# New orders for the begin, the loop and the end of each engine in a three-layer decoder kernel

## The chip, the core and the metric

The kernel runs on one core of a Trainium2 chip. The metric is the time of one execution on the device in microseconds (us), as the median of several runs. Engines are named as the profile does: PE (TensorE, matmuls and turns, that is transposes), DVE (VectorE), ACT (ScalarE), POOL (GpSimd) and SP (SyncE, which here only issues transfers).

## What is computed

32 sequences of 256 tokens with 512 features pass three layers, each with a residual and a layer norm behind it. The inner parts, cut from the reference:

```python
# layer 1: a gated recurrence, in the log domain
f_pre = x @ W_f.T + b_f;  i_pre = x @ W_i.T + b_i;  h_pre = x @ W_h.T + b_h
diff = softplus(-f_pre) - softplus(-i_pre)
log_h = scan(-softplus(diff), -softplus(-diff) + log_g(h_pre))
x = layernorm(x + exp(log_h))
# layer 2: attention of 8 heads against ctx, with a decay from gates
ig, fg = cat(x, ctx, ctx) @ igate_w.T + igate_b, ... @ fgate_w.T + fgate_b
D = exp(log_D - max(log_D))          # log_D from ig and the cumulated log_sigmoid(fg), lower triangle
C = (q @ k.T) / 8 * D
h = (C / (max(|sum(C)|, exp(-max(log_D))) + 1e-6)) @ v, normalised per head
x = layernorm(x + h * norm_w)
# layer 3
x = layernorm(x + x @ (W + up_aux @ lora_up @ lora_down @ down_aux).T + b)
```

## The kernel before

**Tiles and stages.** Two sequences make a pair of 512 tokens (4 tiles of 128); there are 16 pairs. Layer 1 is called a-work, layer 2 b-work, layer 3 f-work. A step `step(q)` does the b-work of pair q, the a-work of pair q+1 (with x turned, and the first of four chunks of 128 features, for pair q+2) and the f-work of pair q-1. `run_steps` (L343) runs steps 0 and 1, a loop over steps 2 to 13, steps 14 and 15, and `last_step(15)`, which is the f-work of pair 15. Products are made of fp16 halves (hi and lo), three matmuls each, so each operand that PE turns is split: ACT copies the hi half out of the PSUM bank, DVE subtracts to get the lo half.

**Order.** Each engine has its own hand-written sequence of calls in its own `step`, and waits on semaphores. An instruction that waits holds back all that stands behind it on its engine. PSUM has eight banks: 0 to 2 hold the products of a-work, X (3 and 4) takes turns and attention scores in the order of `X_ORDER`, Y (5) takes gates and the spread maximum, Z (6 and 7) takes the attention values (`att`) and f-work.

**Begin.** PE turns the three weights first (`prep_mixer`, L483: 12 groups of four 128x128 turns, alternating between banks 3 and 4), then x (`a_turn_x`, L543), and then starts the products of pair 0 (`a_product`, L555 to 557). ACT copies w_hi (L1106), loads its exp/log table (L1117), waits for the biases (`bias_set`), then copies xT_hi (L953) and starts the exponentials (`a_exp` L961/963, `a_soft` L972 to 977). DVE makes w_lo (L1327) and then waits for all small transfers together (`small_loaded`) before it makes the negated biases (L1342 to 1344), the sum of two gate rows (L1346, of which the turned gate weights are made) and xT_lo (L1366). SP issues everything: W_f, x, W_i, W_h, then the three biases (bias_in, elements of 4 bytes), gate rows, LoRA parts, gate biases and ffn_b (L433 to 444), and then ctx and more.

**In a step.** For each half (one sequence) PE makes scores in four groups of two heads (`b_scores`, L666 to 671), spreads the row maximum (L655); ACT makes the decay (L1032/1034), POOL masks it (L1861), DVE multiplies (weights, L1498) and PE forms the values (L690 to 692) in Z. `take_out(q, half, u)` (ACT, L1045) empties Z after four heads, and the next four heads' values wait for it. f-work runs among these: `f_last` (PE, L730 to 733) into Z, `f_take` (ACT, L1089) out of Z into y3, statistics and `f_shift3` (DVE, L1595 to 1607), and `f_out` (ACT, L1095), the last layer norm on four tiles. POOL scales and adds the head norm of a pair (L1877, L1884). In step 0, which has no f-work, `prep_last` prepares the weights of layer 3 (PE, the splits on ACT and DVE) at the places of `f_turn_x2`, and `b_max_back` (L642), which DVE's floor (L1488) waits for, stands behind the fourth.

**End.** Step 15 has b-work and the f-work of pair 14, but no a-work. `last_step` then normalises layer 2 of pair 15 (`apply2`, L1081), turns it (L711) and runs its f-work.

## Time and profile before

| what | us |
|---|---|
| median of 3 runs (lowest to highest) | 1332.42 (1332.02 to 1335.11) |
| profiled execution, its own time | 1334.0 |
| span of its profile | 1332.0 |
| PE busy in the span | 1232.7 (93%) |
| DVE busy | 1068.7 (80%) |
| ACT busy | 1038.7 (78%) |
| POOL busy | 387.8 (29%) |

Busy time is what an engine spent in instructions. A share of the whole span says little here, since begin, loop and end have different limits; the rows below cut the span into these stages. The granted clock is the share of full speed (2.4 GHz) at which PE was allowed to run: 1.00 is full speed, 0.50 is the lower level, 1.2 GHz. A time in brackets behind an instruction is the idle time of its engine just before it, with what ended that.

### The profile page before, as it was taken

To read this page: it belongs to the slowest core of one execution; us is meant where nothing else is said; L and a number is where in the kernel's file an instruction comes from. 1 tells how busy PE (TensorE), PEld (TensorE's weight loads), DVE (VectorE), ACT (ScalarE), POOL (GpSimd) and SP (SyncE) were. 2 spreads that over 40 slices of the span, in tenths; PEclk is the share of its full clock that TensorE was granted. 3 is DMA by queue.
4 is the path that set the end of the run, shared out by engine and by line. 5 is a ranking of instruction groups with operands and counts; after the bars stand their busy time and mean duration, and the time that the engine had idled before them with its cause. 6 is when DMAs were issued, how large, how long until landed. Compare 5 with 4: busy or idle time off the path is not lost. (4 is left out here: it accounts for less than half of the span.)

```text
span 1332.0 us, 25918 instructions
## 1 busy us (share of the span) xinstructions
PE 1232.7 (93%) x8400; PEld 765.1 (57%) x8400; DVE 1068.7 (80%) x2865; ACT 1038.7 (78%) x2201; POOL 387.8 (29%) x434
## 2 busy tenths in 40 slices
PE   4969799999999999999999999999999999997765
PEld 3435466666565656666565656666565656556452
DVE  3554888979798888979798888979798988978554
ACT  3665788897978898898979798897979898884434
POOL 3111332333332342332323332422332322421220
PEclk7989999999999999999999999999999999996677
DMA  6210111203012121203012121203011120201000
GB/s 203 71 64 1 48 48 36 93 1 99 28 47 79 47 79 47 79 0 118 8 47 79 47 79 47 79 5 121 0 61 65 47 79 16 80 16 48 1 32 32
DMA packets 65506, 72.52 MB, mean 54 GB/s; under 512 B 5828, under 2 KB 38596, under 8 KB 65467
## 3 DMA queue, kind: packets, MB, share of 16 engines
q1 hardware_dynamic: 65466, 72.03, 16.2%
q8 instruction: 21, 0.34, 0.1%
q14 instruction: 19, 0.15, 0.0%
HBM read 55.24 MB, written 16.78 MB: 54 GB/s over the span
## 5 line engine op out<-in xcount | busy, mean ns | idle before, releaser
L555 PE MATMUL bank<-xT_hi,w_hi 128*128 128x512 f16 x768 | 293.6, 382 | 9.4 <-DVE cand L1389 8.6
L1861 POOL TENSOR_SCALAR_AFFINE_SELECT dec<-dec 128x256 f32<-128x256 f32 x256 | 126.8, 519 | 588.7 <-ACT dec L1034 588.6
L556 PE MATMUL bank<-xT_lo,w_hi 128*128 128x512 f16 x768 | 292.8, 381 | 0.0
L557 PE MATMUL bank<-xT_hi,w_lo 128*128 128x512 f16 x768 | 292.5, 381 | 0.0
L1498 DVE SCALAR_TENSOR_TENSOR wts<-bank,dec 128x384 f32<-128x384 f32 x256 | 134.5, 548 | 56.1 <-PE bank L671 49.5
L1032 ACT ACTIVATE dec<-bank,a_tok 128x256 f32<-128x256 f32 x256 | 120.9, 472 | 41.6 <-PE bank L655 39.7
L555 PEld LDWEIGHTS bank<-xT_hi,w_hi 128*128 128x128 f16 x768 | 80.8, 105 | 87.3 <-issue 17.3
L974 ACT ACTIVATE soft<-soft 128x512 f32<-128x512 f32 x192 | 119.6, 630 | 12.9 <-DVE soft L1371 8.9
L557 PEld LDWEIGHTS bank<-xT_hi,w_lo 128*128 128x128 f16 x768 | 75.4, 98 | 92.1 <-issue 2.2
L1850 POOL TENSOR_TENSOR fgate<-splus 128x512 f32<-128x512 f32 x64 | 81.7, 1276 | 149.2 <-DVE splus L1392 149.2
L1877 POOL TENSOR_TENSOR hn<-hn,normw_bc 128x1024 f32<-128x1024 f32 x31 | 75.1, 2423 | 157.5 <-DVE hn L1551 157.5
L1392 DVE SCALAR_TENSOR_TENSOR splus<-bank,bias_in,soft 128x512 f32<-128x512 f32 x128 | 94.9, 741 | 27.9 <-ACT soft L974 27.1
L690 PE MATMUL bank<-ctx_v,wts 128*128 128x65 f32 x512 | 101.9, 282 | 7.6 <-ACT att L1045 7.1
L556 PEld LDWEIGHTS bank<-xT_lo,w_hi 128*128 128x128 f16 x768 | 75.5, 98 | 56.9 <-issue 1.1
L691 PE MATMUL bank<-ctx_v,wts 128*128 128x65 f32 x512 | 101.9, 282 | 0.0
L692 PE MATMUL bank<-ctx_v,wts 128*128 128x65 f32 x512 | 101.9, 282 | 0.0
L731 PE MATMUL bank<-w_hi,x2T_hi 128*128 128x512 f16 x256 | 98.9, 386 | 0.0
L732 PE MATMUL bank<-w_lo,x2T_hi 128*128 128x512 f16 x256 | 98.3, 384 | 0.0
L733 PE MATMUL bank<-w_hi,x2T_lo 128*128 128x512 f16 x256 | 98.1, 383 | 0.0
L1034 ACT ACTIVATE dec<-bank,a_tok 128x128 f32<-128x128 f32 x256 | 94.9, 371 | 0.0
L690 PEld LDWEIGHTS bank<-ctx_v,wts 128*128 128x128 f32 x512 | 81.1, 197 | 17.8 <-ACT att L1045 7.6
L1407 DVE TENSOR_TENSOR_SCAN hid<-fgate,neg_in 128x256 f32<-128x256 f32 x128 | 82.9, 689 | 2.2
(185 smaller groups left out, 2893.0 us busy)
## 6 DMA issues: line engine op xcount, KB each, us to landing
x_in<-in_x_dram SPq DMA_DIRECT2D x16, 1024.0 KB, 6.4
x_res<-in_x_dram SPq DMA_DIRECT2D x16, 1024.0 KB, 7.2
ctx_v<-in_ctx_dram SPq DMA_DIRECT2D x64, 256.0 KB, 3.3
out_dram<-y SPq DMA_DIRECT2D x15, 1024.0 KB, 5.9
x<-in_L_attn_W_f_dram SPq DMA_DIRECT2D x1, 1024.0 KB, 5.4
y<-in_L_attn_W_i_dram SPq DMA_DIRECT2D x1, 1024.0 KB, 9.8
hid<-in_L_attn_W_h_dram SPq DMA_DIRECT2D x1, 1024.0 KB, 12.4
y<-in_L_ffn_W_dram SPq DMA_DIRECT2D x1, 1024.0 KB, 8.6
```

The costliest lines, as they stand in the source:

```text
L555: pe.matmul(to[:, :], hi, xT_hi[:, part, :], start=(part == 0), stop=False)
L556: pe.matmul(to[:, :], hi, xT_lo[:, part, :], start=False, stop=False)
L557: mm = pe.matmul(to[:, :], lo, xT_hi[:, part, :], start=False, stop=(part == CH - 1))
L690: pe.matmul(Z[0][:, col], wts[:, h, 0:P], ctx_v[:, 2 * b, h // 2, own], start=True, stop=True)
L691: pe.matmul(Z[1][:, col], wts[:, h, P:SEQ], ctx_v[:, 2 * b, h // 2, own], start=True, stop=False)
L692: mm = pe.matmul(Z[1][:, col], wts[:, h, SEQ:KQ], ctx_v[:, 2 * b + 1, h // 2, own], start=False, stop=True)
L731: pe.matmul(to[:, :], hi, w_hi[:, 3, part, :], start=False, stop=False)
L732: pe.matmul(to[:, :], hi, w_lo[:, 3, part, :], start=False, stop=False)
L974: nc.scalar.activation(to, to, ACT.Ln, bias=1.0).then_inc(ln_ready, 1)
L1032: nc.scalar.activation(dec[:, h, 0:SEQ], Y[:, n * SEQ:(n + 1) * SEQ], ACT.Exp, bias=a_tok[:, 0, row:row + 1])
L1498: V.scalar_tensor_tensor(out=wts[:, h, :], in0=src[:, 0:KQ], scalar=QK_SCALE, in1=dec[:, h, :], op0=ALU.mult, op1=ALU.mult).then_inc(free, 1)
L1861: last = G.affine_select(out=diag, in_=diag, compare_op=ALU.is_ge, fill=0.0, base=0, pattern=[[0, 2], [1, P]], channel_multiplier=-1)
```

## The change

No instruction of the computation is dropped or added; their order, some banks and one issuing queue change.

- **Begin.** Each engine gets a `begin()` with an order of its own. Turns go round five banks (3 to 7, `PREP`). x of pair 0 is turned behind W_f; W_i and W_h are turned between the products. On ACT the table load comes first, then the three bias transfers, which ACT's queue now issues, under a semaphore of their own (`bias_loaded`). DVE makes the biases behind the first xT_lo; the gate-row sum (`prep_rows`) still waits for all small transfers, and stands between the w_lo of W_h. PE's `prep_gates` waits for it ahead of the product (pair 0, chunk 1, f, part 2). SP issues the small transfers in two interleaved halves, and x of pair 1 and W_ffn ahead of ctx.
- **Steps.** PE, ACT, DVE and POOL get new orders of the same calls. PE: more `f_last` between scores(1,0) and scores(1,1); `b_max_back` ahead of the fourth `f_turn_x2` (or `prep_last`). ACT: the second `f_take` behind `b_decay(0, 2)`, and in steps 0 to 14 `f_out` ahead of `take_out(1, 0)`.
- **End.** Step 15 and `last_step` become one `end(15)` with an order of its own (`X_END` for the X banks). The f-work of pair 14 starts earlier on PE. On ACT `f_out(14)` moves from ahead of `take_out(1, 0)` to behind the splits of pair 15's first half. DVE's head norm and statistics of pair 14 stand between the splits of ctx and x1. Two of the last turns (`yT`) come two products earlier.

Cut to its core, SP's begin, DVE's biases and gate rows, and PE's begin:

```diff
+            def begin():
+                load_weights(0, W_f)
+                load_x_in(0)
+                load_weights(1, W_i)
+                load_weights(2, W_h)
+                load_small(0)
+                load_small(1)
+                load_rows()
+                load_x_res(0)
+                load_x_in_when(1, CH)
+                load_ffn_weights()
+                load_ctx(0, 1)
+                load_ctx(0, 0)
+                load_x_in_when(2, 2 * CH)
...
+            def prep_biases():
+                dve.wait_ge(bias_loaded, 16 * 3)
...
+            def prep_rows():
+                dve.wait_ge(small_loaded, 16 * (len(SMALL_DMAS) + PARTS))
...
+                prep_turn(2, 3)
+                prep_gates()
+                a_product(0, 1, 0, 2, None, True)
+                a_product(0, 0, 2, 1, None, True)
+                a_product(0, 0, 2, 2, None, True)
+                a_product(0, 0, 2, 3, None, True)
```

ACT's step, where f_out goes ahead of the third `take_out`, and ACT's end:

```diff
+                if f and a:
+                    f_out(q - 1)
+                if turn:
+                    a_exp(q + 2, 0, 1)
+                    a_soft(q + 2, 0, 1)
+                b_take_out(q, 1, 0)
...
                 b_take_out(q, 1, 1)
...
+                f_rstd3(q - 1, steps_f)
+                b_head_rstd(q, 1, steps_e)
+                rstd2_of(q, 0, steps_e)
                 apply2(q, 0)
...
+                f_split_x2_of(0, 3, xb)
+                f_out(q - 1)
+                rstd2_of(q, 1, steps_e)
```

**PE, start of the program.** x2, y3 and hid hold W_f, W_i and W_h as loaded. Before:

```order
L483 MATMUL bank<-ident,x 128x128 x16
L483 MATMUL bank<-ident,y 128x128 x16
L483 MATMUL bank<-ident,hid 128x128 x16
L543 MATMUL bank<-ident,x_in 128x128 x16
L555 MATMUL bank<-xT_hi,w_hi 128x512
L556 MATMUL bank<-xT_lo,w_hi 128x512
L557 MATMUL bank<-xT_hi,w_lo 128x512
```

After (L510 is a weight's turn, L519 a turn of x, L601 to 603 a product):

```order
L510 MATMUL bank<-ident,x 128x128 x16
L519 MATMUL bank<-ident,x_in 128x128 x12
L601 MATMUL bank<-xT_hi,w_hi 128x512
L602 MATMUL bank<-xT_lo,w_hi 128x512
L603 MATMUL bank<-xT_hi,w_lo 128x512
L519 MATMUL bank<-ident,x_in 128x128 x4
L510 MATMUL bank<-ident,y 128x128 x8
```

The first product moved from behind 64 turns to behind 28, and the turns of W_i and W_h now stand between products.

**ACT, second half of a loop step**, at `take_out(1, 0)`. Before:

```order
L1043 REGISTER_ALU
L1045 ACTIVATE att<-bank 128x260 x2
L1095 ACTIVATE y<-y,shift,rstd 128x512 x4
L963 ACTIVATE soft<-bank,neg_bi 128x512
L971 REGISTER_ALU
L972 ACTIVATE soft<-soft 128x512
L974 ACTIVATE soft<-soft 128x512
```

After (L1305 is f_out, L1255 take_out):

```order
L1305 ACTIVATE y<-y,shift,rstd 128x512 x4
L1173 ACTIVATE soft<-bank,neg_bi 128x512
L1181 REGISTER_ALU
L1182 ACTIVATE soft<-soft 128x512
L1184 ACTIVATE soft<-soft 128x512
L1253 REGISTER_ALU
L1255 ACTIVATE att<-bank 128x260 x2
```

take_out(1, 0) moved behind f_out and behind three soft instructions of the next pair's i gate, which had followed it.

**ACT, the end**, from the last norm of pair 14 to the turned x2 of pair 15. Before:

```order
L1095 ACTIVATE y<-y,shift,rstd 128x512 x4
L1045 ACTIVATE att<-bank 128x260 x4
L994 ACTIVATE s_rstd<-s_var,eps 128x16
L996 ACTIVATE s_rstd<-s_rstd 128x16
L994 ACTIVATE rstd<-mv,eps 128x2
L996 ACTIVATE rstd<-rstd 128x2
L1081 ACTIVATE x<-x,shift,rstd 128x512 x2
L1064 ACTIVATE x2T_hi<-bank 128x256 x4
```

After (L1255 take_out, L1291 apply2, L1274 the splits, L1305 f_out):

```order
L1255 ACTIVATE att<-bank 128x260 x4
L1204 ACTIVATE rstd<-mv,eps 128x4
L1206 ACTIVATE rstd<-rstd 128x4
L1204 ACTIVATE s_rstd<-s_var,eps 128x16
L1206 ACTIVATE s_rstd<-s_rstd 128x16
L1204 ACTIVATE rstd<-mv,eps 128x2
L1206 ACTIVATE rstd<-rstd 128x2
L1291 ACTIVATE x<-x,shift,rstd 128x512 x2
L1274 ACTIVATE x2T_hi<-bank 128x256 x4
L1305 ACTIVATE y<-y,shift,rstd 128x512 x4
```

f_out moved from ahead of both take_outs to behind the splits of the first half.

## Rows read from the trace of the kernel before

**Rows 1.** Stages: from:to, length, busy per engine, granted clock, DMA share, GB/s

```profile
0.00:102.12 102.12, 71.48 (x319) 37.73 (x320) 47.51 (x79) 53.75 (x88) 23.66 (x40) 0.85 0.35 110
102.12:182.85 80.73, 71.38 (x500) 45.62 (x499) 57.41 (x156) 55.78 (x118) 18.94 (x24) 0.97 0.09 28
480.72:554.69 73.97, 73.29 (x520) 45.65 (x519) 64.82 (x177) 63.70 (x136) 23.51 (x25) 1.00 0.17 56
1149.90:1226.29 76.39, 67.11 (x447) 45.30 (x446) 62.45 (x169) 55.57 (x122) 21.48 (x24) 0.86 0.13 44
1226.29:1296.15 69.86, 51.04 (x338) 35.14 (x336) 37.93 (x104) 30.35 (x74) 18.05 (x21) 0.74 0.05 19
1296.15:1332.00 35.85, 17.16 (x68) 7.76 (x68) 17.54 (x53) 14.28 (x32) 0.00 (x0) 0.69 0.08 29
```

**Rows 2.** Waits of PE, begin and step 0: total, times, longest

```profile
PE bank L543 <- DVE xT_lo L1366: 11.9, 2, 6.9
PE bank L555 <- DVE cand L1389: 8.6, 3, 4.6
```

**Rows 3.** ACT's instructions in the begin: start, duration

```profile
7.53 0.60 ACT L1106 ACTIVATE w_hi<-bank 128x512 f16<-128x512 f32 x1 [5.43 <-PE bank L483]
...
21.33 1.28 ACT L1117 ACT_TABLE_LOAD   x1
29.58 1.09 ACT L953 ACTIVATE xT_hi<-bank 128x512 f16<-128x512 f32 x2 [6.97 <-DVE bias_gap L1344]
...
36.42 0.69 ACT L963 ACTIVATE soft<-bank,neg_bf 128x512 f32<-128x512 f32 x1 [2.87 <-PE bank L557]
...
41.60 0.69 ACT L961 ACTIVATE soft<-bank,neg_bh 128x512 f32<-128x512 f32 x1 [0.58 <-PE bank L557]
```

**Rows 4.** DVE's instructions in the begin

```profile
29.10 0.17 DVE L1342 TENSOR_SCALAR neg_bf<-bias_in 128x4 f32<-128x4 f32 x1 [7.06 <-DMA att<-in_L_ffn_b_dram]
...
29.46 0.67 DVE L1346 TENSOR_TENSOR wts<-wts 16x512 f32<-16x512 f32 x1
```

**Rows 5.** SP's queue: when and how long it issues the small transfers

```profile
3.44 2.08 SPq L441 DMA_DIRECT2D bias_in<-in_L_attn_b_f_dram  x1
...
8.09 2.58 SPq L441 DMA_DIRECT2D bias_in<-in_L_attn_b_h_dram  x1
...
20.41 0.87 SPq L444 DMA_DIRECT2D att<-in_L_ffn_b_dram  x3
```

**Rows 6.** Busy time while pair 0's exponentials run

```profile
41.60:97.10 55.50, 43.25 (x204) 20.13 (x204) 34.25 (x56) 37.47 (x64) 7.29 (x6) 0.96 0.11 37
```

**Rows 7.** DVE in step 0, its floor

```profile
133.03 0.25 DVE L1488 TENSOR_TENSOR floor<-decay_cum,bank 128x16 f32<-128x16 f32 x2 [5.52 <-PE bank L642]
```

**Rows 8.** Waits of PE in eleven loop steps, 269.34 to 1087.09

```profile
PE bank L666 <- DVE wts L1498: 5.2, 11, 0.5
PE bank L580 <- DMA ctx_v<-in_ctx_dram: 2.5, 6, 0.6
```

**Rows 9.** ACT in one loop step: take_out(1, 0), then f_out

```profile
540.25 0.65 ACT L1045 ACTIVATE att<-bank 128x260 f32<-128x260 f32 x2
541.69 2.93 ACT L1095 ACTIVATE y<-y,shift,rstd 128x512 f32<-128x512 f32 x4 [0.79 <-DVE shift L1607]
```

**Rows 10.** PE in the same step: the values behind take_out(1, 0)

```profile
545.86 0.33 PE L690 MATMUL bank<-ctx_v,wts 128*128 128x65 f32 x2
```

**Rows 11.** Waits of PE from 1149.9 to the end

```profile
PE bank L711 <- ACT x L1081: 8.2, 1, 8.2
PE bank L690 <- ACT att L1045: 7.1, 3, 6.7
```

**Rows 12.** ACT in the end

```profile
1285.95 2.93 ACT L1095 ACTIVATE y<-y,shift,rstd 128x512 f32<-128x512 f32 x4 [4.42 <-DVE shift L1607]
```

**Rows 13.** DVE in the end

```profile
1283.71 2.20 DVE L1607 SCALAR_TENSOR_TENSOR shift<-mv,rstd 128x4 f32<-128x4 f32 x1
```

**Rows 14.** PE in the end

```profile
1289.47 0.69 PE L690 MATMUL bank<-ctx_v,wts 128*128 128x65 f32 x2 [6.68 <-ACT att L1045]
```

More of the change, by code:

```diff
@@ L335, in x_step, with run_steps @@
             before = start + (first if q > 0 else 0) + inner * max(min(q, PAIRS - 2) - 1, 0)
-            before += (last if q > PAIRS - 2 else 0) + (end if q > PAIRS - 1 else 0)
-            return XBank(x_uses(*stages(q)) if q < PAIRS else X_LAST, before)
-        PREP_LAST = 3 * CH + 4
-        X_BANK_0 = XBank(X_START, 0)
-        X_BANK_1 = XBank([("xT", c) for c in range(CH)] + [("hT", t) for t in range(TILES)], len(X_START) // 2)
-        def run_steps(eng, step, last_step):
+            before += last if q > PAIRS - 2 else 0
+            return XBank(x_uses(*stages(q)) if q < PAIRS - 1 else X_END, before)
+        PREP = (bank[3], bank[4], bank[5], bank[6], bank[7])
+        PREP_X = CH
+        PREP_W = (0, 2 * CH, 3 * CH)
+        PREP_GATES = 4 * CH
+        PREP_LAST = PREP_GATES + 4
+        X_BANK_0 = XBank(X_FIRST, 0)
+        def run_steps(eng, begin, step, end):
+            begin()
             step(0)
@@ L348, in run_steps @@
                 step(j)
-            for q in (PAIRS - 2, PAIRS - 1):
-                step(q)
-            last_step(PAIRS - 1)
+            step(PAIRS - 2)
+            end(PAIRS - 1)
         def stages(q):
@@ L457, in _ @@
                 step(j)
-            for q in range(PAIRS - 3, PAIRS):
-                step(q)
-            store_last()
+            step(PAIRS - 3)
+            step(PAIRS - 2)
+            end(PAIRS - 1)
             sp.wait_ge(stored, 16 * (PAIRS - 1))
@@ L551, in a_product @@
                     pe.wait_ge(emptied, q * CH + c)
-                if c == 0 and n == 0:
+                if first:
+                    if c == 0:
+                        pe.wait_ge(prep_free, (PREP_X if n == 0 else PREP_W[n]) + part + 1)
+                elif c == 0 and n == 0:
                     x_emptied(xb, "xT", part)
@@ L559, in a_product @@
                     mm.then_inc(ready, 1)
-            def a_products(q, c, n, xb, first=False):
-                for part in range(CH):
-                    a_product(q, c, n, part, xb, first)
             def a_turn_hidden(q, t, xb):
@@ L944, in _ @@
+                f_last(q, 2, 0, xb)
+                f_last(q, 2, 1, xb)
+                f_last(q, 2, 2, xb)
+                f_last(q, 2, 3, xb)
+                f_last(q, 3, 0, xb)
+                f_last(q, 3, 1, xb)
+                f_last(q, 3, 2, xb)
+                f_last(q, 3, 3, xb)
+            run_steps(pe, begin, step, end)
         @block.scalar
         def _(act):
+            act.preload_act_table_set("natural_log_exp_and_others")
+            for n, b in enumerate((b_f, b_i, b_h)):
+                with nc.allow_non_contiguous_dma(reason="small weights, once"):
+                    act.dma_start(bias_in[:, n, :], b.rearrange("(c p) -> p c", p=P)).then_inc(bias_loaded, 16)
@@ L1250, in step @@
                     a_soft(q + 2, 0, 1)
+                b_take_out(q, 1, 0)
+                if f and not a:
+                    f_out(q - 1)
+                if turn:
                     a_exp(q + 2, 0, 2)
```

1078 lines of the change are left out of this document (707 added, 371 removed), and 4 rows, old and new, of the table X_END.

## The prediction

> **What bounds the kernel now.** I read the stages first [rows 1], then PE's waits in each, then the instructions around the longest of them. A loop step takes 73.97 us of which PE works 73.29 at full clock: in the middle of the program PE is the bound, and nothing but PE's own 0.7 us can be won there. There are 13 such steps (1 to 13). The first 102.12 us, up to the first copy of turned ctx, hold only 71.48 us of PE work, and part of that at the lower clock level (granted 0.85 on the mean). Step 0 (80.73 us, PE 71.38), step 14 (76.39, PE 67.11) and the last 105.7 us (69.86 + 35.85, PE 51.04 + 17.16, granted 0.74 and 0.69) are likewise not full. So about 31 us of PE idleness lie in the begin, 9 in step 0, 9 in step 14 and 38 in the end. The change must earn its time there; the loop can at best stand still.
>
> **The begin.** In order of time: ACT has w_hi at work from 7.53 us on, loads its second table at 21.33 (1.28 us), and then waits 6.97 us for the biases before xT_hi at 29.58 [rows 3]. The biases are made at 29.10 after 7.06 us of waiting, and what DVE waited for is ffn_b, the last small transfer, which SP issued at 20.41, not the biases themselves [rows 4, 5]. PE waits 11.9 us in its turns of x for the xT_lo that this holds up [rows 2]. So the first exponential stands at 36.42 and the third, of the h gate, at 41.60 [rows 3]. From there to 97.10 ACT is busy 37.47 of 55.50 us, PE 43.25, DVE 34.25 [rows 6]: none is full, they wait for one another, PE 8.6 us of it for cand [rows 2].
>
> The change takes x ahead of W_i and W_h and frees the biases from the other small transfers. The first product can start when 28 turns and the first splits are done, an estimate of 13 to 16 us: w_hi from 7.53 (or up to 2.3 us later, below) and 5 copies of 0.60 us bring xT_hi, and DVE and the biases follow by 1 to 3 us. The first exponential is then at 19 to 23 instead of 36.42. But not all of these 15 us stay. The gate-row sum still waits for every small transfer. SP issues ffn_b up to 7.7 us earlier (three issues of at most 2.58 are gone from its queue), but the transfers land by their own pace, so I take 28 to 29 us as before, with 26 as the other bound [rows 4, 5]. PE's prep_gates waits for that sum in the middle of the products, and behind it stand one f product of chunk 1 and the last three h products of chunk 0. A matmul of this stage takes 43.25/204 = 0.21 us on the mean [rows 6], a product of three 0.64. Four products stand behind the wait up to the end of chunk 0's h, 2.5 us, twice that at the lower clock level; with its start at 29 the exponential of h comes at about 34 instead of 41.60, 8 us earlier, with ACT having done the f and i parts of chunk 0 and W_h's copies under that wait.
>
> From 34 on ACT has the same 37.47 us of work left, so it could end at 72, and PE, which has done some 14 products, 9 of its 43.25 us, by then, at 68. The old order took 18 us more than ACT's work [rows 6]; the new one interleaves chunks, and I leave it 3 to 8 us of waits. The stage then ends between 76 and 82, plus what x apply costs as before: against 102.12 a gain of 17 to 28, of which I take **-23**. What is late next is ACT, 37.47 us of work behind a start set by the gate rows.
>
> The three bias transfers now go ahead of everything on ACT, behind its table load. Their issue took SP 2.08 to 2.58 us each [rows 5], so at most 7.7 us on ACT, behind a table load of 1.28 [rows 3] that starts near 0.8: ACT is free by 9.8 instead of being idle until 7.53. Cost 0 to 2.3 us on the first copy, hidden by the wait for the gate rows at 28; I take 0.
> The Trainium skill, page "DMA: Bandwidth & Descriptors", section "Issuing engines are not separate DMA queues", says that transfers started by different engines share the same 16 DMA engines and interleave, and that a second issuing engine saves only issue time, usually small. By that rule moving the biases alone brings nothing but those issue times, and the small transfers end as late as before; by the rows the same is true of the gate rows, and the gain comes from the biases' own semaphore.
>
> **Step 0.** DVE's floor waits 5.52 us for max_back [rows 7], which moves ahead of one of four preparations of layer 3's weights. One of four equal parts is 1.4 us of that wait, and the splits that are queued behind it on DVE come earlier. **-2** (0 to -4).
>
> **Steps 1 to 13.** PE waits 5.2 us for weights in eleven steps, at most 0.5 each, and 2.5 us for ctx in six of them [rows 8], 0.7 us a step. With five f_last instead of two ahead of scores(1,1) the first should go. Against it, take_out(1,0) now stands behind f_out (2.93 us) and an i-gate chain on ACT. Before, take_out ran at 540.25 and the values that need its banks at 545.86, so 5.0 us were free [rows 9, 10]; in the new order values(1,4) also stands later on PE, behind scores(1,3). New waits of 0.5 us or so at values(0,0), which needs the second f_take, are possible. I take -0.3 a step, **-4** in 13 steps, with -10 (all 0.7 gone) and +8 (0.6 a step new) as bounds.
>
> **Step 14.** 9 us of idleness, and a reordering that was not made for it alone: **-2** (-5 to +2).
>
> **The end.** Here one chain costs most. DVE's shift of pair 14 starts at 1283.71 and takes 2.20 us, ACT's f_out waits 4.42 us for it and then takes 2.93 us, take_out(1,0) is queued behind it, and PE waits 6.68 us before the values at 1289.47 [rows 12 to 14]; what follows runs partly below full clock, the granted clock of this stage being 0.74 [rows 1]. In the new order f_out stands behind the splits of the first half, where ACT has nothing else until the second norm. Its 2.93 us are hidden by PE's 8.2 us wait for apply2 and what follows [rows 11]; if that cover fails they come back whole. I count 6.7 for the wait, and 2.5 for the clock and the shift beside the weights. The f-work of pair 14 fills earlier idleness, 3 products of 0.64 us: 2. Head norm and statistics of pair 14 ahead of the splits cost about 1, a POOL add that DVE now waits for before it splits. In the tail two turns come two products earlier, 1.3 us. 6.7 + 2.5 + 2 - 1 + 1.3 is about **-11**, between -17 and -2.
>
> **Sum.** -23 - 2 - 4 - 2 - 11 = -42 us, against the span of 1332.0: 1290. The profiled execution took 1334.0 and the median of the runs is 1332.42, so the span stands for the median within half a us.
>
> **The rivals.**
> *The loop gains too (12%).* If PE's waits all go in the loop (-9) and begin and end reach their upper bounds in part (-28, -15), the sum is -56 and the time about 1276. For it: PE has no other wait in the loop. Against it: two of its orders put more on one bank.
> *The begin gains half (20%).* If products queue behind prep_gates until 29 and PE then works at the lower clock level, as it did in part of the old begin (0.85), the begin gives 12, and new waits of 0.5 us a step in the loop cost 6: -12 - 2 + 6 - 2 - 11 is -21, 1311.
> *The change does not do what it says (9%).* Were the first ctx or W_ffn late, since they now stand behind x of pair 1, what the begin wins would be given back as a wait in step 0: -6 net there, -11 in the end, 1315.
> *Slower (4%).* f_out ahead of take_out(1,0). If shift comes so late in the step that f_out starts after the 5 us that are free [rows 9, 10], PE's values wait for f_out's remainder plus the i-gate chain of three instructions, up to 3.5 us a step, 13 times 3.5 = 46 us, and the gains of 42 are gone: 1336. It decides from 42/13 = 3.2 us a step. For it: f_out had already waited 0.79 us for the shift in the old place. Against it: DVE makes the shift earlier or as early, and the chain is short.
>
> **How the numbers follow.** The forecast has 55%, between 1280 and 1300 by its own bounds. The range 1270 to 1312 takes in the loop's gain and the half begin and leaves out the other two and their edges. 0.3% of 1332 is 4 us, about what a measurement of this kernel can tell from no change. Only the slower rival ends above 1336, and a nought needs both begin and end to fail: faster 92%, same 4%, slower 4%.
>
> **What would show it.** First exponential near 20 and the h gate's first near 34, and the first ctx copy at 76 to 82: the begin. An idle PE ahead of prep_gates' turn: the gate rows. Loop steps of 73.5 to 74: the loop; a wait of the values for ACT's take_out there would be the slower rival. No wait of some 6 us ahead of the last values: the end. The prediction fails if the stage before the first ctx copy stays above 90, or a loop step passes 75.

## The result and the profile after

| | before | after |
|---|---|---|
| median of 4 runs each, us | 1332.62 (1332.02 to 1335.11) | 1268.99 (1268.60 to 1271.38) |
| ratio of after to before, 95% interval | | 0.952 [0.950, 0.953] |
| span of the profiled execution, us | 1332.0 | 1267.0 |
| granted clock over the span | 0.958 | 0.979 |

The change wins 64 us. The prediction was 1290 with a range from 1270 to 1312: the sign was right, the size a third too small, and the time lies 1 us below the range.

These are the stages of after, cut where [rows 1] cuts them: at the first ctx copy of each step, and at the last value product. Columns: from:to, length, then busy time of PE, PEld, DVE, ACT, POOL, the granted clock, DMA share, GB/s.

```profile
0.00:75.24 75.24, 61.89 (x321) 33.75 (x322) 44.04 (x79) 51.61 (x87) 20.35 (x36) 1.00 0.43 136
75.24:157.13 81.89, 73.19 (x499) 45.20 (x498) 57.07 (x156) 55.45 (x119) 22.41 (x28) 0.94 0.13 40
449.54:522.76 73.22, 72.76 (x520) 45.36 (x519) 64.16 (x179) 63.69 (x136) 22.24 (x25) 1.00 0.18 57
1108.02:1181.57 73.55, 63.37 (x447) 41.46 (x446) 60.22 (x172) 56.01 (x125) 21.00 (x24) 0.91 0.14 45
1181.57:1232.60 51.03, 42.92 (x338) 30.22 (x336) 33.16 (x97) 26.43 (x66) 15.50 (x21) 0.86 0.02 7
1232.60:1267.00 34.40, 17.03 (x71) 7.86 (x70) 18.38 (x59) 17.52 (x38) 2.33 (x1) 0.76 0.16 61
```

Set against [rows 1]:

| stage | before | after | gain | predicted |
|---|---|---|---|---|
| begin | 102.12 | 75.24 | 26.9 | 23 |
| step 0 | 80.73 | 81.89 | -1.2 | 2 |
| steps 1 to 13 | 967.05 | 950.89 | 16.2 | 4 |
| step 14 | 76.39 | 73.55 | 2.8 | 2 |
| step 15 and tail | 105.71 | 85.43 | 20.3 | 11 |
| sum | 1332.0 | 1267.0 | 65.0 | 42 |

Two terms are far off: the loop by 12 us and the end by 9.

**The begin.** ACT's bias issues (ACTq is its queue), its copies and exponentials, and DVE's biases and gate-row sum, to be held against [rows 3 to 5]:

```profile
0.85 0.50 ACTq L1154 DMA_DIRECT2D bias_in<-in_L_attn_b_f_dram  x1
...
7.96 0.60 ACT L1316 ACTIVATE w_hi<-bank 128x512 f16<-128x512 f32 x1 [5.87 <-PE bank L510]
...
13.21 0.49 DVE L1650 TENSOR_SCALAR neg_bf<-bias_in 128x4 f32<-128x4 f32 x1 [0.51 <-DMA bias_in<-in_L_attn_b_h_dram]
...
17.76 0.69 ACT L1173 ACTIVATE soft<-bank,neg_bf 128x512 f32<-128x512 f32 x1 [0.65 <-PE bank L603]
...
25.25 0.68 DVE L1657 TENSOR_TENSOR wts<-wts 16x512 f32<-16x512 f32 x1 [4.10 <-DMA att<-in_L_ffn_b_dram]
...
29.24 0.72 ACT L1192 ACTIVATE fgate<-fgate,bias_gap 128x512 f32<-128x512 f32 x1 [4.41 <-POOL fgate L2252]
29.87 0.67 ACT L1171 ACTIVATE soft<-bank,neg_bh 128x512 f32<-128x512 f32 x1
```

The first exponential stands at 17.76 instead of 36.42, that of the h gate at 29.87 instead of 41.60. DVE waits 0.51 us for the biases where it had waited 7.06. The gate rows come at 25.25 instead of 29.46, and still hold PE up. Before, PE stood idle from 25 to 30 us and had the lower clock level from 15 to 30; in after it does neither. The first 30 us, before and then after (the column behind POOL's is the granted clock):

```profile
0.00:30.00 30.00, 12.68 (x56) 9.59 (x56) 9.10 (x18) 10.07 (x15) 11.72 (x29) 0.73 0.62 190
```

```profile
0.00:30.00 30.00, 20.98 (x121) 14.63 (x122) 13.00 (x25) 14.70 (x25) 12.97 (x30) 1.00 0.76 239
```

These are waits of PE in begin and step 0 (total, times, longest): 1.8 us for the gate rows, 2.2 for cand instead of 8.6 [rows 2], and in step 0 a new one, 5.2 for ACT's decay:

```profile
PE bank L697 <- ACT dec L1244: 5.2, 3, 3.3
PE bank L601 <- DVE cand L1702: 2.2, 2, 1.8
PE bank L527 <- DVE wts L1657: 1.8, 1, 1.8
```

**The loop.** Eleven steps of before, and the same eleven of after, columns as above:

```profile
251.64:1069.58 817.94, 807.77 (x5701) 502.15 (x5700) 715.09 (x1948) 701.30 (x1496) 258.53 (x275) 1.00 0.17 57
```

```profile
224.56:1028.41 803.85, 800.13 (x5700) 499.07 (x5700) 703.55 (x1948) 700.49 (x1497) 244.53 (x275) 1.00 0.18 58
```

Same instructions, same clock, 14.1 us less. Of it only 6.5 us is idleness of PE (10.2 before, 3.7 after); the other 7.6 left PE's *busy* time. Measured from the start of one group of matmuls to the start of the next, the eight groups of scores began some 1.7 us a step later than the matmuls ahead of them took before, and 0.8 in after (an estimate from the timelines of these eleven steps). Of these 0.9 us a step the waits listed in [rows 8] hold 0.5. DVE lost 11.5 us of busy time and POOL 14.0, also without an instruction less; 8 of DVE's come from one small instruction a step (0.87 us to 0.15, see one_more_flast). In ACT's second half of a step, f_out (L1305) now runs ahead of the i gate and take_out(1, 0) (L1255), and DVE makes the shift (L1920) ahead of the head norm (L1862), where it had stood behind it:

```profile
433.19 0.99 DVE L1811 SCALAR_TENSOR_TENSOR wts<-bank,dec 128x384 f32<-128x384 f32 x2
434.10 0.15 DVE L1920 SCALAR_TENSOR_TENSOR shift<-mv,rstd 128x4 f32<-128x4 f32 x1
434.37 1.22 DVE L1862 TENSOR_TENSOR hn<-att,s_mean 128x1024 f32<-128x1024 f32 x1
...
435.67 2.92 ACT L1305 ACTIVATE y<-y,shift,rstd 128x512 f32<-128x512 f32 x4
438.49 0.67 ACT L1173 ACTIVATE soft<-bank,neg_bi 128x512 f32<-128x512 f32 x1
...
440.39 0.65 ACT L1255 ACTIVATE att<-bank 128x260 f32<-128x260 f32 x2
```

PE's order moved too: it ends the values that take_out(1, 0) empties at 439.11, after f_out, and needs the banks again at 441.37, so 2.3 us lie between. In the step of [rows 9, 10] these values ended at 540.12 and the next began at 545.86.

**The end.** The wait of 6.68 us ahead of the last values [rows 14] is 0.21. f_out of pair 14 runs at 1243.85, in the tail, and its shift takes 0.32 us instead of 2.20 [rows 12, 13]:

```profile
1229.98 0.44 PE L732 MATMUL bank<-ctx_v,wts 128*128 128x65 f32 x2 [0.21 <-ACT att L1255]
...
1234.63 0.32 DVE L1920 SCALAR_TENSOR_TENSOR shift<-mv,rstd 128x4 f32<-128x4 f32 x1
...
1243.85 2.92 ACT L1305 ACTIVATE y<-y,shift,rstd 128x512 f32<-128x512 f32 x4
```

The granted clock of step 15 rose too, from 0.74 to 0.86.

### The profile page after: what moved, and what is told of

It reads as the page before. It is cut to its first block and busy times, and to the rows that moved or that the text cites. A ratio compares the mean times of both kernels' runs of the same rounds, so it can differ in the third digit from the quotient of the medians.

```text
span 1267.0 us, 25939 instructions
## 1 busy us (share of the span) xinstructions
PE 1204.1 (95%) x8400; PEld 748.2 (59%) x8400; DVE 1044.8 (82%) x2865; ACT 1035.0 (82%) x2200; POOL 370.7 (29%) x434
## 5 line engine op out<-in xcount | busy, mean ns | idle before, releaser
L601 PE MATMUL bank<-xT_hi,w_hi 128*128 128x512 f16 x768 | 292.7, 381 | 4.8 <-DVE cand L1702 2.2
L2263 POOL TENSOR_SCALAR_AFFINE_SELECT dec<-dec 128x256 f32<-128x256 f32 x256 | 110.2, 454 | 515.6 <-ACT dec L1244 515.5
L601 PEld LDWEIGHTS bank<-xT_hi,w_hi 128*128 128x128 f16 x768 | 80.6, 105 | 71.4 <-DVE splus L1705 7.6
L2252 POOL TENSOR_TENSOR fgate<-splus 128x512 f32<-128x512 f32 x64 | 81.7, 1276 | 105.3 <-DVE splus L1705 105.3
L733 PE MATMUL bank<-ctx_v,wts 128*128 128x65 f32 x512 | 100.0, 277 | 0.0
L734 PE MATMUL bank<-ctx_v,wts 128*128 128x65 f32 x512 | 99.9, 277 | 0.0
L732 PE MATMUL bank<-ctx_v,wts 128*128 128x65 f32 x512 | 95.3, 268 | 0.2 <-ACT att L1255 0.2
L732 PEld LDWEIGHTS bank<-ctx_v,wts 128*128 128x128 f32 x512 | 82.6, 193 | 12.2 <-ACT att L1255 0.5
```

Source lines behind the costliest of these rows:

```text
L601: pe.matmul(to[:, :], hi, xT_hi[:, part, :], start=(part == 0), stop=False)
L732: pe.matmul(Z[0][:, col], wts[:, h, 0:P], ctx_v[:, 2 * b, h // 2, own], start=True, stop=True)
L733: pe.matmul(Z[1][:, col], wts[:, h, P:SEQ], ctx_v[:, 2 * b, h // 2, own], start=True, stop=False)
L734: mm = pe.matmul(Z[1][:, col], wts[:, h, SEQ:KQ], ctx_v[:, 2 * b + 1, h // 2, own], start=False, stop=True)
L2263: last = G.affine_select(out=diag, in_=diag, compare_op=ALU.is_ge, fill=0.0, base=0, pattern=[[0, 2], [1, P]], channel_multiplier=-1)
```

## The experiments

Ratios are to the kernel before, measured beside the run on the same chip, so a kernel's distance from after is best read by its ratio against 0.952 (0.001 is 1.3 us). "A step" is the mean over steps 1 to 13, from the last value product of one step to that of the next: 74.31 us before, 73.08 after. Line numbers in a fence are those of the kernel named.

### The begin

**bias_waits_all** (after): the biases wait for all small transfers again.

```diff
                 dve.wait_ge(bias_loaded, 16 * 3)
+                dve.wait_ge(small_loaded, 16 * (len(SMALL_DMAS) + PARTS))
```

> The changed kernel, but DVE makes the biases only when all small transfers are there, as before the change; their transfers stay on ScalarE's queue. Theory (the begin's gain rests on the biases' own semaphore): DVE then stands from 12.7 to about 25 us ahead of xT_lo of chunks 1 to 3, the first exponential goes from 17.8 to about 27, that of the h gate from 29.9 to 33 or later, and the time is 1273 to 1279. Rival (the gate-row sum, which waits for the same transfers, binds anyway): 1269 to 1271.

Measured 1278.73, ratio 0.959 [0.957, 0.961]. The wait is back, in one place:

```profile
PE bank L601 <- DVE xT_lo L1643: 11.8, 2, 11.5
```

The first exponential stands at 32.06, that of the h gate at 41.83, and step 0 ends 12.2 us later (164.02 against 151.85); the whole costs 10 us. The theory's time came, by a longer hold-up than it gave. While PE waits its clock falls too, so this price holds both:

```profile
0.00:30.00 30.00, 11.38 (x56) 9.25 (x57) 7.59 (x16) 8.01 (x13) 11.71 (x29) 0.80 0.75 234
```

So the semaphore of their own is the largest of the parts of the begin that the runs take out one by one. It isn't all of it: with the biases late the first ctx copy still comes at 87.21, 15 us ahead of before, and no run takes these 15 apart.

**x_last** (after): x of pair 0 turned behind all twelve weight groups on PE, ACT and DVE, the biases still free.

```diff
                 prep_turn(0, 3)
+                prep_turn(1, 0)
...
+                prep_turn(2, 3)
                 prep_turn_x(0)
```

> The changed kernel, with x of pair 0 turned behind all twelve groups of weights again on PE, ScalarE and DVE, in five banks. Theory (x between the weights lets PE do 14 products before the gate rows arrive): the first product goes from 12.8 to about 19 or 20 us, the first exponential from 17.8 to 23 or 24, about five fewer products are done by 25 us, and the time is 3 to 6 us more, 1272 to 1275. Rival (the gate rows bind, and what is done before them is slack): 1269 to 1271.

Measured 1271.04, ratio 0.953 [0.951, 0.954]. The first product comes at 21.26 instead of 12.75, but the h gate's exponential only 2.3 us later (32.19), and step 0 ends 2.4 later. That is the rival's time: what starts early still meets the gate rows. By the ratio x between the weights is worth about 1 us, and the intervals overlap. The first ctx copy, at 77.56, is 0.6 us behind the latest of the six kernels that have the begin and the first half of a step from after (74.98 to 76.99).

**rows_later** (after): gate-row sum and `prep_gates` moved behind the work that doesn't need them.

```diff
                 prep_turn(2, 3)
-                prep_gates()
                 a_product(0, 1, 0, 2, None, True)
...
                 a_product(0, 0, 2, 3, None, True)
+                prep_gates()
...
-                prep_rows()
                 prep_w_lo(2, 1)
...
                 prep_w_lo(2, 3)
+                prep_rows()
```

> The changed kernel, with DVE's gate-row sum moved behind the splits of W_h and the i gate of chunk 0, and PE's turn of the gate rows behind the four products that stood behind it. Theory (the last small transfer holds DVE 4.1 us, POOL's difference and with it ScalarE's h exponential, at 29.9): the h exponential comes at 27, and 2 to 4 us go, 1265 to 1267. Rival (the work is only done earlier and waited for later): 1268 to 1269.

Measured 1266.57, ratio 0.950 [0.948, 0.952]. The h gate's exponential stands at 27.36, step 0 ends 3.05 us earlier. By its median it beats both kernels; its interval overlaps that of after, so the 3 us rest on the stage's profile. There the first ctx copy, at 73.08, is 1.9 us ahead of the earliest of those six.

### The loop

**old_steps** (after): `step(q)` of PE, ACT, DVE and POOL for steps 0 to 14 taken from before; begin and end stay new.

```diff
             def step(q):
...
-                if f and a:
-                    f_out(q - 1)
-                if turn:
-                    a_exp(q + 2, 0, 1)
...
                 b_take_out(q, 1, 0)
+                if f and a:
+                    f_out(q - 1)
```

> The changed kernel, with the orders of steps 0 to 14 as they were before; begin and end stay new. Theory (the loop's gain lies in the order of the steps themselves): a loop step goes back from 73.1 to about 74.3 us, 13 of them and step 14 give back some 16 + 3 us, and the time is about 1288 us. Rival (the steps got faster because begin and end left transfers or the clock in another state): the steps stay at 73.1 and the time at 1269 to 1272.

Measured 1286.36, ratio 0.965 [0.963, 0.967], 74.27 us a step. So 17 us belong to the order of steps 0 to 14, 15.5 of them to the loop. Which part of it, the next runs ask.

**spread_apart** (before): one product between `b_spread_max` and the scores behind it, at four places.

```diff
-                    a_product(q + 1, 3, 1, 3, xb)
                 b_spread_max(q, 0, 0)
+                    a_product(q + 1, 3, 1, 3, xb)
                 b_scores(q, 0, 0, xb)
```

> The kernel before, with one change in PE's loop order: at the four places where the spread of the maximum stands right ahead of scores, one product or f_last that stood beside it is put between the two. Theory (matmuls that follow the spread at once are held up by 0.17 us, which counts as busy time): the hand-over falls to the 0.1 us that scores cost behind a product, 4 x 0.07 = 0.3 us a step, 4 us in all: about 1328. Rival (a fixed price of the switch, paid wherever the spread stands): 1332, and the step stays at 74.3.

Measured 1333.86, ratio 1.000 [0.999, 1.002]. The hand-over to the scores stays as long as it was: in the step read, the scores began 0.50, 0.31, 0.32 and 0.47 us behind the start of the spread, and now 0.50, 0.31, 0.31 and 0.45 behind that of the last matmul ahead of them. What stands next to them isn't what it costs. This theory fell.

**one_more_flast** (before): a third f_last ahead of scores(1, 1), on the way to the five of the prediction's loop term.

```diff
                     f_last(q - 1, 2, 1, xb)
+                    f_last(q - 1, 2, 2, xb)
                 b_scores(q, 1, 1, xb)
-                    f_last(q - 1, 2, 2, xb)
```

> The kernel before, with one more f_last (0.65 us) between scores(1,0) and scores(1,1), three instead of two, and one fewer behind. Theory (scores(1,1) waits 0.47 us a step for weights, and work put ahead of it fills that wait): 0.5 us a step, 6 us in all: about 1326. Rival (the wait only moves to the next scores or the spread): 1332.

Measured 1362.28, ratio 1.023 [1.020, 1.025], 76.50 a step. None of the theories had a loss of 2.2 us a step. The timeline of one step shows it:

```profile
548.89 2.34 POOL L1877 TENSOR_TENSOR hn<-hn,normw_bc 128x1024 f32<-128x1024 f32 x1
549.04 2.21 DVE L1607 SCALAR_TENSOR_TENSOR shift<-mv,rstd 128x4 f32<-128x4 f32 x1
...
551.28 0.82 ACT L1095 ACTIVATE y<-y,shift,rstd 128x512 f32<-128x512 f32 x1 [2.91 <-DVE shift L1607]
```

The shift, four numbers in each partition, takes 2.21 us where it takes 0.15 elsewhere: it started 0.15 us behind a product on POOL and ends with it. PE's product had only moved the two onto one another. The kernel before has the same in each of its steps with the first shift of layer 2, which takes 0.87 us where the second takes 0.16:

```profile
490.20 2.37 POOL L1884 TENSOR_TENSOR x<-hn,x 128x1024 f32<-128x1024 f32 x1
...
491.71 0.87 DVE L1567 SCALAR_TENSOR_TENSOR shift<-mv,rstd 128x2 f32<-128x2 f32 x1
```

The Trainium skill, page "SBUF — State Buffer", section "Who interferes with whom", says that a DVE instruction with two SBUF inputs contends with a GpSimd instruction that reads SBUF, and that such contention is an exclusive lock. These rows agree: 0.16 and 0.15 us become 0.87 and 2.21, each ending with POOL's instruction.

**old_shifts_apart** and **more_flast_apart** (before, and one_more_flast): both shifts moved out of POOL's way.

```diff
+                    shift2_of(q - 1, 0)
                     b_head_norm(q - 1, 1, steps_f)
...
-                b_head_norm(q, 0, steps_b)
                 b_weights(q, 1, 4, xb)
+                b_weights(q, 1, 5, xb)
                     f_shift3(q - 1)
-                b_weights(q, 1, 5, xb)
+                b_head_norm(q, 0, steps_b)
```

> The kernel before, with two small DVE instructions moved: the shift of the last layer norm ahead of the head norm of the first half (behind the weights it stood between), and the first shift of layer 2's norm ahead of the other head norm. Theory (such a shift, 0.15 us alone, waits for POOL's product or sum of the head norm when it falls beside it: 0.26 and 0.87 us in a loop step, 2.07 and 2.20 in steps 14 and 15): DVE has 0.8 us less to do in a loop step; PE's waits of 0.7 us a step shrink by some of that, -0.3 us a step, and 2 to 4 us go in steps 14 and 15, so 1324 to 1328. Rival (DVE's time there is slack): 1330 to 1333, only the two last steps gain.

> The version with one more f_last between scores(1,0) and scores(1,1) (1362), with the same two shifts moved as in the run beside it. Theory (that version lost because its loop shift now fell beside POOL's product, 2.21 us in every loop step instead of 0.26): the loss of 2.2 us a step goes, and with it PE's wait for weights: a loop step of 73.6 to 74.0, the time 1322 to 1328. Rival (the loss came from the f_last itself, a bank or DVE's order): the time stays near 1360.

Measured 1340.68, ratio 1.005 [1.004, 1.007], and 1334.16, ratio 1.000 [0.999, 1.001]. The shifts take 0.15 to 0.16 us in both. The loss of one_more_flast, 2.2 us a step, is gone, and the collision had made its shift 2.06 us longer: 28 us went with it. The move also lets f_out start earlier, so that isn't the collision's price alone. But the kernel before loses 7 us by it, which neither its theory nor its rival had: PE now waits 13.4 us in twelve steps for x_res, which DVE makes behind the head norm. So the collisions in the kernel before aren't by themselves what the loop won.

**second_half_new** and **first_half_new** (after): in steps 0 to 14 one half of the step has the old order on PE, ACT, DVE and POOL, the other the new one. A place on PE in each, second_half_new first:

```diff
+                    a_product(q + 1, 2, 2, 0, xb)
...
-                    a_product(q + 1, 3, 0, 0, xb)
                 b_turn_gates(q)
+                    a_product(q + 1, 3, 0, 0, xb)
...
-                    a_product(q + 1, 2, 2, 0, xb)
```

```diff
                 b_scores(q, 1, 0, xb)
-                b_spread_max(q, 1, 1)
...
+                b_scores(q, 1, 1, xb)
                     f_last(q - 1, 2, 2, xb)
...
-                b_scores(q, 1, 1, xb)
```

> The changed kernel, with steps 0 to 14 split: up to scores(1,0) on PE, decay(1,0) on ACT, weights(1,0) on DVE and mask(1,0) on POOL each engine keeps the order of before, behind that it has the new one. The old steps altogether gave 1286.4 (74.3 us a loop step), the new ones 1269.0 (73.1). Theory, that the loop's 16 us are won in the second half, where the excess ahead of scores(1,1) and (1,2) fell by 0.68 us a step, 0.54 and 0.14, and the shift of f-work no longer meets POOL's product: 1269 to 1275, a loop step of 73.1 to 73.5. Rival, that they are won in the first half (scores(0,0) and (0,3), 0.19 us a step, f_turn_x2 0.16, shift2 beside POOL 0.7): 1281 to 1287, a step of 74.0 to 74.4. Second rival, that only both halves together bring it: 1283 or more here and in the opposite hybrid.

> The opposite hybrid: in steps 0 to 14 the new order up to scores(1,0), decay(1,0), weights(1,0) and mask(1,0), the order of before behind it. Theory (second half): 1281 to 1287, a loop step of 74.0 to 74.3. Rival (first half): 1269 to 1275. If the two halves add up, the two hybrids' losses against 1269.0 sum to about 17 us.

Measured 1338.97, ratio 1.004 [1.002, 1.005], 77.98 a step; and 1280.98, ratio 0.959 [0.957, 0.961], 73.89 a step. The losses don't add up to 17: the new second half behind the old first one is the worst step of all. PE waits there, at a spread that stands among the values, for ACT's decay, 2.5 us in each step:

```profile
PE bank L697 <- ACT dec L1276: 22.6, 9, 2.5
```

Why this decay comes so late there isn't traced further. The new first half alone brings 0.4 of the 1.2 us a step, the second half the other 0.8, but only behind the first. In first_half_new PE no longer waits for the weights of [rows 8], with two f_last ahead of scores(1, 1) as before.

**fout_behind** (after): f_out behind take_out(1, 0) in steps 0 to 14, as before, but here also behind the i gate's chain, ahead of which it stood in both kernels.

```diff
-                if f and a:
-                    f_out(q - 1)
                 if turn:
                     a_exp(q + 2, 0, 1)
                     a_soft(q + 2, 0, 1)
                 b_take_out(q, 1, 0)
+                if f and a:
+                    f_out(q - 1)
```

> The changed kernel with f_out behind take_out(1,0) and the i-gate chain in steps 0 to 14, where it stood before; everything else is new. Theory, that the place of f_out is no part of the gain, since take_out(1,0) has some microseconds free at either place: 1267 to 1271, a step of 73.0 to 73.2. Rival, that f_out's 2.93 us behind take_out delay the i gate's successors and take_out(1,1) on ACT, and that its move is most of the loop's gain: 1279 to 1285, a step of 73.9 to 74.3. The slower rival of the prediction, that f_out ahead of take_out holds the values back a little even now: 1262 to 1266.

Measured 1276.45, ratio 0.957 [0.954, 0.959], 73.68 a step. Between the theory and its rival: f_out ahead of the i gate instead of behind take_out is worth 0.6 us a step in the new order.

```profile
439.81 0.69 ACT L1173 ACTIVATE soft<-bank,neg_bi 128x512 f32<-128x512 f32 x1 [2.10 <-PE bank L603]
...
441.73 0.65 ACT L1255 ACTIVATE att<-bank 128x260 f32<-128x260 f32 x2
442.27 2.93 ACT L1305 ACTIVATE y<-y,shift,rstd 128x512 f32<-128x512 f32 x4
...
452.28 1.08 ACT L1216 ACTIVATE ctxT_hi<-bank 128x512 f16<-128x512 f32 x2
```

ACT idles 2.10 us ahead of the i gate, since PE's product isn't done. In after f_out fills that hole; here it comes behind it, and everything at the end of ACT's step is later, down to the ctx copies of the next step, for which PE then waits (300 to 1000 us, nine steps):

```profile
PE bank L622 <- DVE ctxT_lo L1748: 2.1, 5, 0.7
```

These 2.1 us are the listed part of some 5 that the nine steps lose. The run doesn't price the change itself, since in the kernel before f_out stood ahead of the i gate too, and no run puts take_out(1, 0) alone back ahead of f_out.

**shift_behind_norm** (after): the shift behind the head norm, as before, f_out in its new place.

```diff
+                b_head_norm(q, 0, steps_b)
                     f_shift3(q - 1)
-                b_head_norm(q, 0, steps_b)
```

> The changed kernel, with one DVE instruction moved in steps 0 to 14: the shift of the last layer norm goes behind the head norm of the first half instead of ahead of it. Theory (it then falls beside POOL's product and takes 2.2 us, and holds up the weights behind it and ScalarE's last norm, which stands ahead of take_out(1,0)): 2 to 4 us in each of 14 steps, 1295 to 1325; this is the slower rival of the prediction in a small form. Rival (there is slack for it): 1269 to 1272.

Measured 1284.89, ratio 0.963 [0.961, 0.965], 74.49 a step in its profile, 1.4 more than after; by the median, 15.9 us more, it is some 1.1. This one move gives back all that the loop had won, but not by the theory's collision: the shift takes 0.16 us, and the time lies below the theory's range.

```profile
442.76 0.16 DVE L1920 SCALAR_TENSOR_TENSOR shift<-mv,rstd 128x4 f32<-128x4 f32 x1
442.95 2.93 ACT L1305 ACTIVATE y<-y,shift,rstd 128x512 f32<-128x512 f32 x4 [1.14 <-DVE shift L1920]
...
447.69 0.65 ACT L1255 ACTIVATE att<-bank 128x260 f32<-128x260 f32 x2
...
448.39 0.44 PE L732 MATMUL bank<-ctx_v,wts 128*128 128x65 f32 x2 [0.89 <-ACT att L1255]
```

f_out waits 1.14 us for the shift, take_out(1, 0) stands behind it and the i gate's chain, and PE's values wait 0.89. That is the mechanism of the prediction's slower rival, at 1.1 to 1.4 us a step.

**old_fout_ahead** (before) and **first_half_fout_ahead** (first_half_new): f_out directly ahead of take_out(1, 0), the shift still behind the head norm.

```diff
-                if f and not a:
+                if f:
                     f_out(q - 1)
                 b_take_out(q, 1, 0)
-                if f and a:
-                    f_out(q - 1)
```

> The kernel before with one edit: in steps 1 to 14 f_out stands directly ahead of take_out(1,0) instead of directly behind it. In the new order this place is worth 0.67 us a step, since f_out fills ACT's idleness ahead of the i gate. In the old order f_out starts when the shift is there, at 541.69 in the step shown, right behind the head norm on DVE, so it starts no earlier. Theory, that the place is worth something only with the shift ahead of the head norm: take_out(1,0) runs at 544.6 instead of 540.25, still 0.6 us ahead of the values at 545.86, and the time stays, 1329 to 1336. Rival, that the place alone brings it: 1321 to 1326. Second rival, that take_out comes too late: 1338 to 1350.

> The hybrid with the new first half and the old second half (1281.0, 73.95 us a step), in which f_out now stands directly ahead of take_out(1,0). The old second half makes the shift behind the head norm, so f_out starts at the same time as in that hybrid. Theory as in the run beside it: nothing won, 1278 to 1285, a step of 73.8 to 74.2. Rival, that f_out's place is what the second half brings: 1270 to 1275, a step of 73.2 to 73.4.

Measured 1341.80, ratio 1.007 [1.006, 1.009], 74.71 a step (0.4 more); and 1286.11, ratio 0.965 [0.963, 0.967], 74.25 a step (0.4 more). The theory had said nothing won, and that f_out's place alone doesn't pay is right. The 0.4 us a step that it costs puts old_fout_ahead into the range of the second rival, but not by its mechanism: take_out doesn't come too late. The timeline of a step of old_fout_ahead:

```profile
542.44 2.93 ACT L1095 ACTIVATE y<-y,shift,rstd 128x512 f32<-128x512 f32 x4 [1.34 <-DVE shift L1605]
545.28 0.63 ACT L1045 ACTIVATE att<-bank 128x260 f32<-128x260 f32 x2
...
548.42 0.43 DVE L1369 TENSOR_SCALAR soft<-soft 128x512 f32<-128x512 f32 x1 [0.59 <-ACT soft L961]
...
549.37 0.44 PE L690 MATMUL bank<-ctx_v,wts 128*128 128x65 f32 x2 [0.56 <-DVE wts L1496]
```

take_out ends at 545.91, and the values behind it begin at 546.62 without a wait. But the gates behind it on ACT are late by the 1.34 us that f_out waited, DVE's cap waits for them, and the weights queued behind the cap make PE's last values wait 0.56.

### The end

**end_flast_late** (after): the f_last of pair 14 that now stand among the first scores and spreads go back behind them.

```diff
-                f_last(q - 1, 0, 0, xb)
                 b_rows(q)
                 b_scores(q, 0, 0, xb)
...
                 b_spread_max(q, 0, 0)
+                f_last(q - 1, 0, 0, xb)
```

> The changed kernel, with the first two tiles of pair 14's last products in the end moved back between the first decays, as they stood before (three products less ahead of the first decay). Theory (they bring PE back to full clock earlier: in the changed kernel the granted clock is 1.00 from about 1197 us, 21 us into the step, before it came only 36 us into it): 5 to 8 us more, 1274 to 1277. Rival (only their own 2 us are moved, as the prediction counted): 1271.

Measured 1272.97, ratio 0.954 [0.953, 0.956]; between the theory and its rival. Step 15 takes 62.50 us instead of 56.79, the whole kernel 4 us more; the loop was 1.6 us shorter in this profile. Ten us of step 15 in each, this kernel first, then after:

```profile
1200.00:1210.00 10.00, 7.83 (x34) 3.74 (x35) 4.33 (x17) 2.71 (x8) 1.51 (x4) 0.52 0.00 0
```

```profile
1200.00:1210.00 10.00, 8.91 (x65) 4.85 (x66) 5.24 (x21) 3.92 (x11) 1.15 (x4) 1.00 0.00 1
```

With the f-work late PE's clock is at 0.52, nearly all of it the lower level, and it does 34 matmuls in the time of 65; the 512-column ones among them take 0.55 to 0.62 us instead of 0.38. PE's listed waits in the step differ by only 1.1 us. So most of the 5.7 us isn't the 2 us of products put into idleness, it is the clock that follows.

**old_fout_late** and **old_fout_shift_late** (before): f_out of pair 14 behind take_out(1, 1); in the second its shift behind the weights too.

```diff
-                if f and not a:
-                    f_out(q - 1)
                 b_take_out(q, 1, 0)
...
                 b_take_out(q, 1, 1)
+                if f and not a:
+                    f_out(q - 1)
```

> The kernel before, with the last norm of pair 14 in step 15 moved from ahead of take_out(1,0) to behind take_out(1,1). Theory (the last norm held up take_out(1,0), so PE's 6.7 us of waiting and the lower clock behind it go): 9 to 10 us less, about 1323. Rival (the norm now stands ahead of the first statistics of pair 15 and delays them by its 2.9 us): about 6 us less, 1326.

> The version of the kernel before with the last norm of pair 14 behind take_out(1,1) (1328.3), in which also DVE's shift for it, 2.2 us beside POOL, goes from between the last weights to behind them in step 15. Theory (with the norm away, the last weights queued behind that shift are what PE waits for, 1.1 and 1.5 us): another 2.5 to 5 us, 1323 to 1326, the term that the prediction gave. Rival (the weights wait for something else, such as the mask on POOL): 1328.

Measured 1328.33, ratio 0.996 [0.995, 0.997], and 1326.62, ratio 0.994 [0.993, 0.996]. The wait of 6.68 us is gone in both, and 5 and 7 us are won: the first a little less than its theory and its rival gave, the second just short of its theory. In the first the shift still runs beside POOL and the weights are queued behind it:

```profile
1285.06 2.21 DVE L1607 SCALAR_TENSOR_TENSOR shift<-mv,rstd 128x4 f32<-128x4 f32 x1
```

## Why the prediction was right and wrong

**What bounds the kernel: wrong for the loop.** "In the middle of the program PE is the bound, and nothing but PE's own 0.7 us can be won there." A step fell by 1.2 us, and over half of that (7.6 of 14.1 us in eleven steps) came out of PE's busy time. PE's busy time here held short waits that the list of waits doesn't show: the scores' late starts of 1.7 us a step had 0.5 in the list, and 0.8 of the 1.7 are left. The Trainium skill, page "Perfetto Trace Analysis", section "Identifying the Most-Contended Engine", says that the busy share of matmuls is no good measure of how close a kernel is to its limit, and to use weight loads' busy share and the achieved FLOPs instead; [rows 1] had PEld at 45.65 of 73.97. The traces agree: the same matmuls kept PE busy for 807.77 us and then 800.13, at the same clock.

**The begin: total right, parts not.** -23 predicted, -26.9 measured; with step 0, -25 against -25.7. First exponential at 17.76 (19 to 23 predicted), first ctx copy 75.24 (76 to 82), h gate 29.87 (34). "The transfers land by their own pace, so I take 28 to 29 us" missed: the last small one was there at 25.25, and even the bound of 26 was late. The bias issues took ACT 0.50 to 0.55 us instead of SP's 2.08 to 2.58 [rows 5], 1.6 in all instead of up to 7.7. Yet "SP issues ffn_b up to 7.7 us earlier" was wrong as well: it was issued at 19.19 instead of 20.41, since transfers that moved up in SP's queue took longer to issue (igate_w 3.10 us instead of 1.35, up_aux 4.38 instead of 0.39). What brought the other 2.7 of the 3.9 us by which the last transfer was there earlier (25.25 against 29.10) isn't shown. Two parts of the cause are shown, the biases' own semaphore by bias_waits_all (10 us) and the gate rows as the next bound by rows_later (2 to 3 us). The clock is a part that the sum had no term for: from 0.73 to 1.00 in the first 30 us. What it gives by itself, and what the rest of the begin's new order brought, no run takes apart.

**Step 0: wrong by 3 us.** DVE's wait ahead of the floor fell from 5.52 us to 2.49, as said; but PE then waited 5.2 us for ACT's decay, which the working did not name as what is late next.

**Steps 1 to 13: wrong, the term -4 with bounds -10 and +8; measured -16.2.** The step that failed is "nothing but PE's own 0.7 us can be won there": it set the bound, and 1.2 us a step were won. In the working of the term two readings were wrong.

First, f_out ahead of take_out(1, 0) was priced by the 5.0 us that were free between take_out and the next values in the old order. In the new order f_out starts before PE has ended the values that take_out empties, so its 2.92 us fill time in which take_out couldn't have run. fout_behind shows the hole, 2.10 us of idle ACT, when f_out stands behind instead, and 0.6 us a step of loss.

Second, "DVE makes the shift earlier or as early" was given no price. It decides: the shift ahead of the head norm, 2.45 us of work, starts f_out early enough, and without it (shift_behind_norm) the loop's whole gain is gone, 1.1 to 1.4 us a step. So the slower rival's mechanism is real, at that size instead of up to 3.5, and old_fout_ahead loses 0.4 us a step by f_out's late start, though not at take_out.

The other expected gain, PE's wait for weights at scores(1, 1), came, but not by more f_last ahead of them: it is gone in first_half_new too, with two f_last as before, and one f_last more in the old order cost 29 us, by the collision.

**Step 14:** -2 predicted, -2.8 measured.

**The end: wrong, -11 with -17 as a bound; measured -20.3.** "The f-work of pair 14 fills earlier idleness, 3 products of 0.64 us: 2" is the term that was mis-sized: 5.7 us of step 15, most of it through the clock. f_out's wait with the shift beside it was taken at 6.7 + 2.5; the two edits in the old order give 5 to 7, so that term was a little too large. That leaves some 8 us (20.3 less 5.7 and 7) which the other moves of the end brought together and no run takes apart.

**The rivals.** The likeliest case was taken at 55%; what came was nearest to the 12% one, the loop's gain with begin and end at their upper parts (1276), and went beyond it. All five terms but step 0's missed on the same side, so their misses added up. What stays open: which of the other moves of the step brings the 0.4 us of its first half, whether the earlier shift and f_out's place would be enough in the old second half, and what take_out's place is worth alone in the new one. The last two weren't tried.

## What to carry to other kernels

A move on one engine has no price of its own. In the new order, with an early shift, f_out ahead of the i gate and take_out was worth 0.6 us a step; with a late shift the same place lost 1.1 to 1.4, and f_out ahead of take_out alone lost 0.4 in the old order. So price a move together with what feeds it, by the hole it fills as well as by what it delays. An engine that is 99% busy can still hide waits, so look at the time from one group of matmuls to the next, not at the busy share. And where an order on one engine changes, look for pairs of instructions on other engines that come to lie beside one another, since a small one can take a large one's time.

## What the runs showed of the hardware

- A DVE instruction of 4 elements a partition with two inputs in SBUF takes 0.15 us alone and up to 2.21 us when it starts during a POOL product of 2.34 us. In the kernel before this happened in the end (2.20 [rows 13]), where the prediction read it as the instruction's length, and in each step to one of 2 elements (0.87 us).
- Three bias transfers, the same on both, took 2.08 to 2.58 us each to issue in SP's queue [rows 5], behind four large ones, and 0.50 to 0.55 in ACT's, as the first there. With them gone, other small transfers took longer behind the same four in SP's: igate_w 3.10 us instead of 1.35.
- In step 15, 10 us with 34 matmuls at a granted clock of 0.52 (end_flast_late) stand against 10 us with 65 at 1.00 (after), by the place of the first f_last of pair 14 alone.
